# Last batch's second layer spread over eight PSUM banks, with biases on TensorE, plain float32 and VectorE normalising

## What was changed

Everything but the order table concerns the last batch (`b == LAST`). The table SLOTS is replaced as a whole, for all batches and engines, with the three new TensorE steps `row`, `out0`, `upb` and the new VectorE steps in it. Cut to its core, the diff is:

```diff
+        ones = sb("ones", [1, S])
+        spare = probs[:, :, :, :, :].rearrange("p a g m s -> p (a g m) s")
+        b1row, wh = rem, rot2
+        hid_bank = [sm[:, 0:512], sm[:, 512:1024], se[:, 0:512], se[:, 512:1024]]
+        qk_bank = [wp, pv]
+        dn_bank = [m0, m1, wp, pv]
...
+        def last_sum(eng, E, b):
+            E.tensor_tensor(x2[:, :, :], scaled[:, :, :], acc[:, :, :], ALU.add).then_inc(sig["b_x2"], 1)
...
# TensorE: biases and residual as products with a row of ones or the identity
+            def row(b):
+                    for p in range(2):
+                        last = nc.tensor.matmul(qk_bank[p][:, :].rearrange("p (n c) -> p n c", n=2), ones[0:1, 0:P],
+                                                bqk[0:1, :].unsqueeze(1).to_broadcast([1, 2, QK]), start=True, stop=False)
...
+            def out0(b):
+                    for t in range(NT):
+                        last = nc.tensor.matmul(wp[:, t * P:(t + 1) * P], ident[:, :], x2[:, t, :], start=(t == 0),
+                                                stop=False)
...
+            def upb(b, h):
+                    for c in range(2 * h, 2 * h + 2):
+                        after(pe, "c_hz", b, c + 1)
+                        last = nc.tensor.matmul(hid_bank[c], b1row[0:1, c * P:(c + 1) * P], ones[0:1, :], start=True,
+                                                stop=False)
...
             def hid(b, c):
+                if b == LAST:
+                    nc.tensor.matmul(hid_bank[HID_ORDER.index(c)], wh[:, c * P:(c + 1) * P], nt, start=True, stop=True)\
+                        .then_inc(sig["c_hp"], 1)
+                    return
...
             def up(b, c):
+                if b == LAST:
+                    after(pe, "c_begun", 0, 3 + c // 2)
+                    nc.tensor.matmul(hid_bank[c], w1[:, c * P:(c + 1) * P], nt3, start=False, stop=True)\
+                        .then_inc(sig["c_up"], 1)
+                    return
...
             def dn(b, h):
+                if b == LAST:
+                    for c in ((0, 1, 2), (3,))[h]:
+                        after(pe, "c_gl", b, c + 1)
+                        for t in range(NT):
+                            at = slice(t * P, (t + 1) * P)
+                            last = nc.tensor.matmul(dn_bank[t][:, at], gl[:, c, at], w2[:, c, :], start=(c == 0),
+                                                    stop=(c == FCH - 1))
...
# ScalarE: tanh and square straight from the bank; no normalising for the last batch's stage C
+                    nc.scalar.activation(th4[:, p], qk_bank[p][:, :].rearrange("p (n c) -> p n c", n=2), ACT.Tanh, scale=0.5)\
+                        .then_inc(sig["c_qt"], 1)
+                    nc.scalar.activation(spare[:, n, :], hid_bank[n], ACT.Tanh, scale=0.5, bias=bhh[:, c:c + 1])
+                    nc.scalar.activation(spare[:, 4 + n, :], hid_bank[n], ACT.Identity, bias=bh[:, c:c + 1])\
+                        .then_inc(sig["c_hz"], 1)
+                    nc.scalar.activation(spare[:, c, :], hid_bank[c], ACT.Square, scale=GELU_A ** 0.5)\
+                        .then_inc(sig["c_u2"], 1)
...
# VectorE: variance + EPS here, GpSimd keeps the power alone; then the normalising
+                    if b == LAST and key in ("c", "d"):
+                        V.tensor_scalar(rstd[key][:, :].unsqueeze(2), mv[key][:, :, 1:2], EPS, None, ALU.add)\
+                            .then_inc(sig[name.replace("mv", "eps")], 1)
+            def normalise(key, src, dst, wait, name, free):
+                    for t in range(NT):
+                        last = V.tensor_scalar(dst[:, t, :], src[:, t, :], mv[key][:, t, 0:1], rstd[key][:, t:t + 1],
+                                               ALU.subtract, ALU.mult)
+            def down_last(b, h):          # the last expert's weighting, straight from the bank
+                    for t in range(2 * h, 2 * h + 2):
+                        last = V.scalar_tensor_tensor(out=scaled[:, t, :], in0=m0[:, t * D:(t + 1) * D],
+                                                      scalar=pick[:, 5, t, NEX - 1:NEX], in1=gb0[:, :], op0=ALU.mult,
+                                                      op1=ALU.mult)
+            def gated_others(b):          # the other seven experts' sum, gated, plus x1
+                    V.tensor_tensor(acc[:, :, :], acc[:, :, :], over_t(gb0[:, :]), ALU.mult).then_inc(sig["b_t"], 1)
+                    V.tensor_tensor(acc[:, :, :], acc[:, :, :], x1[:, :, :], ALU.add).then_inc(sig["b_t"], 1)
...
# SyncE: the last output in two halves
+                if b == LAST:
+                    for h in range(2):
+                        after_all(sp, ("c_out", b, h + 1))
+                        sp.dma_start(out_d[b, :, 2 * h:2 * h + 2, :], yout[:, 2 * h:2 * h + 2, :])\
+                            .then_inc(sig["c_stored"], 16)
...
# the end of TensorE's list (C steps, with the batch), before and after
-  B.down7.15 C.up6.3 C.dn6.0 C.dn6.1 C.xT7 C.qk7.0 C.qk7.1 C.hid7 x4 C.sim7 C.out7 C.xT3 C.up7 x4 C.dn7.0 C.dn7.1
+  B.down7.15 C.up6.2 C.up6.3 C.xT7 C.dn6.0 C.qk7.0 C.dn6.1 C.hid7.0 C.qk7.1 C.hid7.1 C.out0 C.hid7 x2 C.sim7 C.out7
+  C.upb7.0 C.upb7.1 C.xT3 C.up7 x4 C.dn7.0 C.dn7.1
```

More of the change, by code:

```diff
@@ L44 @@
     ("B", "acc"): [(e,) for e in range(1, NEX)],
+    ("B", "downd"): [(h,) for h in range(2)],
+    ("C", "upb"): [(h,) for h in range(2)],
     ("P", "proj"): [(n,) for n in range(2)],
@@ L73 @@
[L73 to L78, removed]
@@ L278 @@
-    ("P", "modst"): dict(sp=(2, 5, 7, 8, 9, 11, 17, 18)),
+    ("P", "load"): dict(sp=(1, 9, 16, 20, 31, 47, 60, 74)),
+    ("P", "stats"): dict(dve=(86, 91, 97, 111, 190, 306, 419, 525)),
+    ("P", "rstd"): dict(pool=(1, 6, 18, 28, 47, 85, 120, 154)),
+    ("P", "xn"): dict(act=(1, 22, 36, 53, 127, 242, 365, 472)),
+    ("P", "xT"): dict(pe=(28, 32, 36, 154, 311, 457, 621, 802)),
+    ("P", "hT"): dict(act=(9, 24, 39, 101, 188, 280, 384, 497)),
+    ("P", "lo"): dict(pool=(2, 13, 23, 44, 66, 97, 133, 165)),
@@ new lines @@
+    ("A", "load"): dict(sp=(7, 34, 42, 58, 68, 85, 92, 105)),
+    ("A", "vcopy"): dict(pool=(4, 35, 57, 91, 124, 159, 190, 215)),
+    ("A", "wog"): dict(dve=(132, 236, 311, 433, 500, 595, 706, 815)),
+    ("B", "load"): dict(sp=(17, 38, 50, 62, 77, 90, 103, 111)),
+    ("B", "oT"): dict(pe=(144, 292, 441, 611, 769, 934, 1089, 1224)),
+    ("B", "ot"): dict(act=(94, 178, 270, 378, 479, 582, 679, 782)),
+    ("B", "y"): dict(pe=(147, 296, 454, 615, 776, 939, 1092, 1225)),
+    ("B", "x1"): dict(dve=(169, 252, 344, 444, 546, 650, 747, 834)),
@@ new lines @@
+    ("B", "stats"): dict(dve=(170, 253, 345, 445, 547, 651, 748, 835)),
+    ("B", "rstd"): dict(pool=(37, 62, 96, 128, 162, 194, 219, 247)),
+    ("B", "xn"): dict(act=(99, 183, 283, 383, 485, 588, 684, 786)),
+    ("B", "xT"): dict(pe=(157, 309, 471, 624, 786, 948, 1099, 1229)),
+    ("B", "hT"): dict(act=(102, 187, 288, 385, 487, 591, 686, 788)),
+    ("B", "lo"): dict(pool=(41, 65, 101, 131, 163, 195, 222, 250)),
+    ("B", "gate"): dict(pe=(160, 312, 475, 645, 795, 954, 1103, 1231)),
+    ("B", "logits"): dict(dve=(175, 260, 358, 465, 557, 659, 755, 839)),
@@ new lines @@
+    ("C", "hids"): dict(dve=(296, 301, 335, 339, 409, 413, 440, 442, 514, 522, 550, 552, 629, 635, 645, 648, 714, 718,
+        723, 728, 794, 796, 802, 804, 855, 858, 860, 862, 909, 910, 912, 914)),
+    ("C", "sim"): dict(pe=(452, 616, 789, 940, 1084, 1178, 1258, 1302)),
+    ("C", "simmax"): dict(dve=(340, 446, 556, 652, 742, 805, 867, 913)),
+    ("C", "simexp"): dict(act=(278, 382, 494, 587, 678, 745, 812, 847)),
+    ("C", "simsum"): dict(dve=(343, 449, 561, 654, 746, 807, 870, 915)),
+    ("C", "out"): dict(pe=(461, 625, 810, 950, 1097, 1188, 1269, 1303)),
@@ new lines @@
+    ("C", "w2g"): dict(pool=(11, 129, 164, 198, 226, 233, 259, 270)),
+    ("P", "e0hi"): dict(act=(17, 19, 20, 26, 27, 32, 35, 38)),
+    ("P", "e1hi"): dict(act=(4, 6, 18, 21, 25, 31, 33, 43)),
+    ("P", "whhi"): dict(act=(7, 8, 10, 11, 12, 40, 41, 85)),
+    ("P", "small"): dict(act=(2, 3, 5, 15, 16, 29, 37, 79)),
+    ("P", "e1lo"): dict(pool=(3, 8, 9, 14, 17, 20, 21, 22)),
+    ("P", "mod1"): dict(dve=(87, 88, 92, 94, 95, 110, 167, 209)),
+    ("P", "whlo"): dict(dve=(89, 99, 101, 102, 103, 126, 129, 141)),
@@ new lines @@
+    ("P", "e0lo"): dict(dve=(98, 108, 112, 125, 135, 142, 144, 160)),
+    ("P", "modst"): dict(sp=(2, 3, 4, 6, 8, 11, 12, 13)),
+    ("B", "downd"): dict(dve=(4, 32, 36, 38, 39, 41, 42, 43, 44, 45, 46, 47, 50, 77, 888, 890)),
+    ("B", "gsum"): dict(dve=(35, 53, 54, 55, 57, 58, 85, 889)),
+    ("C", "row"): dict(pe=(1, 2, 3, 24, 25, 26, 27, 1226)),
+    ("C", "upb"): dict(pe=(5, 6, 7, 8, 9, 10, 11, 12, 13, 14, 20, 21, 22, 23, 1304, 1305)),
+    ("C", "out0"): dict(pe=(4, 15, 16, 17, 18, 19, 62, 1299)),
@@ L307, with elsewhere @@
 }
+IN_OTHER_BANKS = ("xT", "qk", "hid", "sim", "out", "xT3", "up", "dn")
+def elsewhere(stage, step, b):
+    return b == LAST and stage == "C" and step in IN_OTHER_BANKS
 PER_BATCH = {
```

(200 more changed lines are left out.)

258 lines of the change are left out of this document (130 added, 128 removed), and 176 rows, old and new, of tables (SLOTS, act).

## The computation

```python
x = L0_attn_x                                          # [8, 512, 128]
# layer 0 (stages P, A, B of the kernel)
h = _layernorm(x) * (1 + ca) + sa
x = x + ga * attention_16_heads_with_rope(h)           # softmax over 512 keys
h = _layernorm(x) * (1 + cb) + sb
x = x + gb * mixture_of_8_experts_top2(h)              # silu(h @ w0) * (h @ w1) @ wo, all experts
# layer 1 (stage C of the kernel)
h = _layernorm(x) * (1 + ca) + sa
normed = _layernorm(h) * ln_g + ln_b
v, gate = split(silu(normed @ W_hidden + b_hidden))    # 2 x 256
qk = silu(normed @ W_qk + b_qk)                        # 256
q, k = qk * os_gamma[0] + os_beta[0], qk * os_gamma[1] + os_beta[1]
attn = softmax(einsum('bid,biD->bdD', q, k) / 512)     # 256 x 256
y = (v * attn.sum(-1) * gate) @ W_out + b_out + h
x = x + ga * y
h = _layernorm(x) * (1 + cb) + sb
x = x + gb * (gelu(h @ w1[batch] + b1[batch]) @ w2[batch] + b2[batch])   # 128 -> 512 -> 128
```

## The kernel as it stood

| | before |
|---|---|
| median of 3 runs | 1123.76 us (1121.76 to 1127.0) |
| the profiled execution's own time | 1125.82 us |
| its span in the profile | 1123.9 us |
| mean granted TensorE clock | 0.904 |
| busy: PE / VectorE / ScalarE / GpSimd | 928.9 / 774.5 / 667.8 / 437.2 us |
| last row of the timeline: store of batch 7 issued at | 1121.18 us |

### Its profile

How to read it: one execution, slowest core, us unless ns; L and a number is a source line. 1 busy time by engine, 2 the same in 40 slices (tenths; PEclk the granted TensorE clock), 3 DMA queues, 4 the chain that set the end, 5 groups by cost and what they waited for, 6 DMA issues and landing times. The chain is left out here.

```text
span 1123.9 us, 15611 instructions
## 1 busy us (share of the span) xinstructions
PE 928.9 (83%) x5148; PEld 512.3 (46%) x5148; DVE 774.5 (69%) x1445; ACT 667.8 (59%) x1202; POOL 437.2 (39%) x561
## 2 busy tenths in 40 slices
PE   2337789998999899998998899899998998796545
PEld 0211124553555446553654465444654664675332
DVE  4456777678777887888787868787778454575622
ACT  0514665656667775686467666667667668455223
POOL 0631032117542636352374437323635344543400
PEclk8556988998999999999999999999999999799555
DMA  7344000401411401040012200420100100100100
GB/s 227 83 131 88 2 29 22 77 1 41 85 40 32 78 29 53 12 88 1 15 40 59 67 24 2 103 42 1 35 13 8 36 8 13 34 8 0 34 0 10
DMA packets 61104, 46.97 MB, mean 42 GB/s; under 512 B 18992, under 2 KB 56720, under 8 KB 59680
## 3 DMA queue, kind: packets, MB, share of 16 engines
q1 hardware_dynamic: 61024, 45.97, 16.4%
HBM read 30.73 MB, written 14.73 MB: 40 GB/s over the span
## 5 line engine op out<-in xcount | busy, mean ns | idle before, releaser
L1301 DVE TENSOR_REDUCE negmax<-scores_for_max 128x2 f32<-128x1024 f32 x256 | 312.7, 1221 | 75.5 <-PE scores_for_max L832 73.2
L1076 ACT ACTIVATE probs<-scores 128x1024 f32<-128x1024 f32 x256 | 262.1, 1024 | 94.7 <-PE scores L856 93.4
L1586 POOL TENSOR_TENSOR acc<-acc,scaled 128x512 f32<-128x512 f32 x56 | 72.5, 1295 | 233.2 <-ACT scaled L1165 233.1
L866 PE MATMUL weighted_values<-probs,vaug 128*32 128x512 f32 x1024 | 146.6, 647 | 1.9 <-ACT probs L1076 1.7
L930 PEld LDWEIGHTS shared_ab<-eo,mu 128*128 128x128 f32 x1024 | 128.6, 191 | 40.2 <-issue 29.6
L930 PE MATMUL shared_ab<-eo,mu 128*128 128x128 f32 x1024 | 140.9, 281 | 6.7 <-ACT scaled L1165 4.1
L832 PE MATMUL scores_for_max<-ks,qs 48*128 48x512 bf16 x512 | 105.2, 407 | 39.5 <-DVE negmax L1301 36.1
L524 PE MATMUL expert_units<-hb_hi,e_lo 128*128 128x512 f32 x224 | 112.6, 503 | 16.2 <-DVE mu L1391 8.3
L1116 ACT ACTIVATE th<-expert_units 128x512 f32<-128x512 f32 x112 | 66.9, 597 | 92.3 <-PE expert_units L526 91.3
L1385 DVE SCALAR_TENSOR_TENSOR mu<-th,expert_units 128x512 f32<-128x512 f32 x112 | 76.7, 685 | 62.4 <-ACT th L1116 61.5
L856 PE MATMUL scores<-qs,ks 51*128 51x512 bf16 x512 | 103.4, 400 | 12.8 <-ACT probs L1076 11.3
(11 more groups left out here) (229 smaller groups left out, 1595.9 us busy)
## 6 DMA issues: line engine op xcount, KB each, us to landing
parts_d<-parts SPq DMA_DIRECT2D x16, 384.0 KB, 2.6
qs<-parts_d SPq DMA_DIRECT2D x14, 384.0 KB, 6.4
ks<-parts_d SPq DMA_DIRECT2D x14, 384.0 KB, 9.5
w<-in_L_ffn_w SPq DMA_DIRECT2D x16, 256.0 KB, 3.5
parts_d<-parts SPq DMA_DIRECT2D x16, 256.0 KB, 2.9
xp<-in_L_attn_x SPq DMA_DIRECT2D x8, 256.0 KB, 3.0
probs<-in_L_ffn_w_kernel SPq DMA_DIRECT2D x2, 1024.0 KB, 8.6
parts_d<-parts SPq DMA_DIRECT2D x16, 128.0 KB, 2.8
```

What stands on the lines that cost most here:

```text
L866: last = nc.tensor.matmul(pv[32 * j:32 * j + 32, :], vaug[:, kt, PAIRS * (j // 2) + GP * g + j % 2, :], probs[:, kt % 2, j % 2, j // 2, :] ...
L1076: nc.scalar.activation(probs[:, kt % 2, j, :, :].rearrange("p m s -> p (m s)"), se[:, :], ACT.Exp)\
L1301: V.tensor_reduce(negmax[:, g % 2, :, n], sm[:, :].rearrange("p (m s) -> p m s", m=2), AX, ALU.max, negate=True)\
```

## Timing with the edit

Faster: a run takes 2.9% less time than it did.

The changed kernel takes 1089.15 us (median of four runs, 1087.69 to 1090.55) against 1122.76 us for the kernel before beside it. The ratio is 0.9709, 95% interval 0.9684 to 0.9733, that is 32.7 us less (the two medians lie 33.6 us apart). The profiled execution took 1090.55 us with a span of 1088.7 us.

What follows compares the result with a forecast made beforehand. The prediction took one serial chain through one bank, in the last batch's stage C, to bound the kernel, with no engine full. Savings of 7 + 10 + 7 + 4 - 2 = 26 us gave 1097 us, range 1085 to 1110.

Steps and rivals of the forecast that it cites:

- What bounds it: Last batch's stage C, alone after about 1034 us: no engine is full; one serial chain through one bank bounds it.
- Entry and normalising: Start of the last batch's stage C: three normalisings save about 1.8 us each, folding the last expert about 2: 7 us.
- W_hidden and q and k: Last batch, second qz to sim product: four W_hidden chunks with own banks hide behind VectorE; net 10 us saved.
- batch 6's down products: Now behind the last batch's transposes, 3.8 us each; counted against the saving from W_hidden products, leaving net 10 us.
- Up and down products over four banks: Last batch's feed-forward: pipelined over four banks, three chunks' down products done early; saves 7 us and 4 us.
- Bias products on TensorE: Last batch's feed-forward: they cost TensorE some 7 us at the low clock, of which 2 us show.
- The clock: Last batch's end: TensorE working more densely may raise its clock, taking up to 5 us more off; outside the sum.
- The order of the earlier batches: Seven earlier batches: their new order taken as neutral, with 5 us to either side.
- The strongest way to the other side: New order costs earlier batches about 4.5 us each, eating all the gain: 1130 us; slower by over 0.5% given 0.03.

## Afterwards

### Why the prediction was right in direction and size, and which of its steps missed

Main cause: before the change, the last batch's second layer ran alone at the end, as one serial chain through one PSUM bank and one pair of SBUF tiles, with TensorE about half idle and mostly at the 1.2 GHz level. From the last expert product to the end it took 91.8 us; with separate banks and tiles it takes 58.8 us. The 32.9 us between them match the measured gain, 32.7 us of 1122.8 (ratio 0.9709, 0.9684 to 0.9733); one pair of executions gives them to about 3 us. The forecast was 26 us, which from 1123.76 us gives 1097.8 and was put as 1097 us, with a range down to 1085; 1089.15 was measured, 8 us under it and 4 us inside the range.

- **What bounds it**: the forecast said no engine, but a serial chain through one bank. That was right, with a correction. With the W_hidden products alone put back into one bank, the trace showed 2.1 us more from the first statistics to the end; with one pair of SBUF tiles for the copies as well, the kernel was 5.9 us slower (1 to 11 us), and the product of q and k (sim) started 6.1 us later. In that last kernel the wait is a chain: the third product waits for the bank, the bank for ScalarE's copies, the copies for tiles that VectorE frees only after its q and k work, and sim stands behind on TensorE. The kernel before shows the same wait: its second pair of copies waited 3.88 us for VectorE. The forecast named the bank and passed over the tiles. Bank and tiles together gave back about half of the 11.4 us that the change saved between the input of the q and k product and sim; the tiles alone were not undone.
- **Entry and normalising**: the forecast took 7 us for folding the last expert's weighting into VectorE's steps and for three normalisings on VectorE. That was too large. The entry gave 1.4 us instead of 2, the normalisings, from statistics to normalised rows, 1.15, 0.8 and 1.3 us instead of 1.8 each: 4.6 us. The four VectorE operations took 1.11 us and not 0.9, and the power on GpSimd took 1.48 and 1.47 us instead of 1.04 in the two normalisings where it started beside a VectorE step with two SBUF inputs. The same stretches lost 1.2 us more by other ways, so 5.8 in all: a VectorE step between the first two normalisings no longer ran beside GpSimd (0.69 us instead of 1.76), and the transposes, which had waited 1.1 us for the shared bank, started at once.
- **W_hidden and q and k**: the forecast had the W_hidden products hide behind VectorE's q and k work, net 10 us after what batch 6's down products take. It was 11.4 us up to the start of sim, and that the two numbers lie so close is partly luck. About 3.1 us came from something the forecast did not have: three of VectorE's eight q and k steps no longer run beside GpSimd's work (1.65 to 1.76 us each, and 0.68 without it). This is read from the traces and was not undone in a run. The Trainium skill, page "SBUF — State Buffer", section "Who interferes with whom", says that a VectorE instruction with two SBUF inputs contends with a GpSimd instruction that reads SBUF. By that rule a step slows only beside GpSimd, and the traces agree: 0.68 us alone, 1.76 us right behind a start on GpSimd. That batch 6's down products stand in the chain's way was right in kind, but with most of them left out (4.3 of 5.6 us) the trace was 1.5 us shorter, not 3.8 or more: the q and k product then started 2.3 us earlier but took 2.07 us instead of 1.21, as the clock had not yet risen.
- **Up and down products over four banks**: the forecast was 7 us for the four chunks of the up product of the feed-forward part (128 to 512 channels) and 4 us for the down products behind them. The traces have 7.0 us (15.97 to 9.00) and 4.7 us (6.98 to 2.29).
- **Bias products on TensorE**: the forecast let 2 us of them show. In the changed kernel it was 0.1 us: they ended 0.2 us after the normalising that they run beside, partly at the higher clock. In the run with one bank and one pair of tiles the clock was low there, and they held up the chain by 3.0 us; so the term is not zero in general.
- **The clock**: the forecast named it as "up to 5 us more" but put nothing for it into the sum. This is the largest term that was missing. The sim product alone fell from 6.5 to 3.7 us, 2.9 us of the gain (5.2 us in another execution with the old end). Added products that nothing reads, in the kernel before, held the granted clock at 1.00 from sim on and took 9.5 us off (ratio 0.9915, 0.9883 to 0.9946) with the chain as it was. That is what the clock was worth there. The changed kernel gets only a part of it, as its out product still took 3.57 us and not 2.02, so the 9.5 us are no term to add to the others. The Trainium skill, page "TensorE: Matmul & The Clock Gate", section "What's actually happening", says that the gate sets the clock by how busy TensorE has been recently; the trace agrees, with 1.00 from the sim product to the down products where the added products kept TensorE busy, and 0.50 to 0.64 from sim to the last up chunk without them.
- **The order of the earlier batches**: taken as neutral, and right. With the new order alone, up to the last expert products, the ratio was 1.0003 (0.9979 to 1.0028). The strongest way to the other side, 4.5 us for each of seven batches from the new order, is thereby excluded.

Sum of the misses, in us: 1.4 (W_hidden), 0.7 (down), 2 (bias), 2.9 and 0.8 (sim, and what follows it to the third statistics), 0.4 (the rest) less 1.2 (normalising), 7.0 in all: 26 + 7.0 = 33. Only the normalising missed the other way.

What stays open is, first, how the 7.0 us of the up part divide between the overlap of chunks and the clock. The up products in one bank made the kernel 16.9 us slower, but that undoes more than the change did, and the order of ScalarE's and VectorE's chunks with four banks kept was not run. The tiles alone put back, the W_hidden product in split float32r on separate banks, and `keep` (three operations on the second layer's residual) back on GpSimd were not run either.

### What to carry to other kernels

Where one batch runs alone at the end, follow its chain and give each product whose reader is late its own bank, and its copies their own tiles. Read from the trace which of the two is freed last; the bank that seems to be the cause can be a small part of it. Count TensorE's products there at the granted clock of the stretch, and ask what the clock will be once the gaps close; if gaps cannot be closed, products that nothing reads, sized to fit the waits, buy part of it, here 9.5 us (6 to 13). Look for GpSimd steps beside VectorE steps that are on the path, and move those that need not be there.

### What the runs showed of the hardware

- At the 1.2 GHz level a product takes about twice as long. With the up products in one bank, a bias product and an up product took 4.1 us together, with 2.9 us of idle time before each pair and a granted clock of 0.50; in the changed kernel the last two up products took 0.94 us each.
- A product with a single contracting row (1x512, float32) takes as long as one with 128 rows: 2.04 us beside 2.08 us at the same clock. A bias by TensorE was nearly free where TensorE waited anyway (0.1 us), and cost 2.04 us a chunk, at the 1.2 GHz level, where it stood in the chain.
- VectorE steps of 128x512 with two SBUF inputs took 1.65 to 1.76 us just behind a start on GpSimd and 0.68 us alone; GpSimd's 128x4 power took 1.47 us where it started beside such a step and 1.01 to 1.04 us elsewhere.
- A program's time moved 0.8% from run to run with the same body (1117.6 to 1126.3 us for the kernel before in one set), so a 2 us difference between two single traces, as at the last expert product here, means nothing until it is timed.
